# Another order of the stages of a Swin block on all engines of one core

## The chip, the core and the metric

One NeuronCore of a Trainium2 chip: TensorE (PE; its weight loads are listed as PEld), VectorE (DVE), ScalarE (ACT), GpSimd (POOL), and SyncE (SP), which issues the DMAs of x and of the result. Time is device time in microseconds (us) of one execution; ratios come from executions of both kernels on one chip.

## The reference

A Swin transformer block in fp32 on x of 16 images, 56x56 tokens, 96 channels; windows of 7x7 = 49 tokens, 12 heads of 32, MLP of 384:

```python
x1 = x + window_attention(ln(x, ln1_g, ln1_b))     # rolled by 3, masked, with relative positions
h  = ln(x1, ln2_g, ln2_b)
out = x1 + gelu(h @ w_mlp1 + b_mlp1) @ w_mlp2 + b_mlp2
# window_attention: qkv = x @ w_qkv; softmax(q k^T / sqrt(32) + pos + mask) v, then @ w_out + b_out
```

## The kernel before

The image is cut into 128 blocks: one row of eight windows of one image, 392 tokens, handled as four pairs of windows (98 tokens each). Every engine runs its own list of stages once a step; step s works on several blocks at once (a stage with s - 1 works on the block before). The lists are the five functions named step, one an engine (lines 283, 398, 510, 744, 962), and run_steps (line 87) passes them: nine steps written out ahead (s = -3 to 5), a hardware loop of 29 turns with four steps each, and the rest written out behind. The last instruction of a turn jumps back to the first, 28 times. An engine takes its instructions strictly in the order of its list; between engines there are semaphores alone. So the order written in the lists is the schedule, and where the step is cut decides which stage stands first in the loop.

PE's stages, with their matmuls per call (each has its own weight load): qk_chunk, v_pair and up_chunk multiply 97 rows of fp32r in three passes (3 matmuls; hi and lo parts, line 813); hT_block and h2T_block transpose normed rows (4, fp32); scores multiplies q by k for one pair, 48 small matmuls of 32 rows to 49 columns, in four row groups; transpose_probs turns half of the probabilities of a pair (3, of 113x113); probs_times_v has 48 of 49 rows to 32 columns; project (6) and down_block (24) use the full array in fp32. A step has 503 matmuls on PE.

Between scores and transpose_probs of a pair lies the softmax: add_bias, maximum (DVE), subtract_max (POOL), exponential (ACT), softmax_sum, reciprocal (DVE), divide (POOL). ACT copies what PE makes out of PSUM (take_qk, take_v, take_pT, take_oT, the upper halves of hT and h2T). The query/key tile qk_ps, the value tile v_ps, the half transposition's pT_ps and the MLP's up_ps are one PSUM bank each, so every chunk waits until the one before has been copied; for instance

```python
def qk_chunk(b, n):
    if n == 0: eng.wait_ge(hT_ready, b.count(1, 1))
    else:      eng.wait_ge(qk_ready, b.count(2 * CH, n))   # ACT's copy of chunk n - 1
```

The MLP goes through up_chunk 0 to 2 (PE), square and tanh (ACT), tanh_argument and gelu (DVE), down_block (PE) and result (DVE).

Of the kernel before, what the change touches and what calls it, by code (L numbers as in the profile page):

```python
# [105 lines left out]
def build_swin_block(nc, x, w_qkv, pos_emb, w_out, b_out, ln1_g, ln1_b, ln2_g, ln2_b,  # L106
                     w_mlp1, b_mlp1, w_mlp2, b_mlp2, identity, reverse, mask, out):
    with ExitStack() as ctx:
# [157 lines left out]
        @block.sync  # L266
        def _(eng):
            @stage
            def load(b):

                if some(n := (b - 4).count(PAIRS, PAIRS)):
                    eng.wait_ge(x1_ready, n)
                eng.dma_start(x_in[:, b.ring(4)].rearrange("p a n -> p (a n)"),
                              x[bass.ds(b.count(1), 1)].rearrange("a p n -> (a p) n")).then_inc(x_loaded[b.ring(4)], 16)

            @stage
            def store(b):

                eng.wait_ge(result_ready, b.count(1, 1))
                eng.dma_start(out[bass.ds(b.count(1), 1)].rearrange("a p n -> (a p) n"),  # L280
                              x1[:, b.ring(4)].rearrange("p a n -> p (a n)")).then_inc(stored[b.ring(4)], 16)

            def step(s):
                store(s - 3)
                load(s + 3)
                if (s + 3).is_block(0):

                    load_rest(eng)

            run_steps(eng, step)  # L290

            for i in range(4):
                eng.wait_ge(stored[i], 16 * (BLOCKS // 4))
# [3 lines left out]
        def _(eng):  # L297
# [72 lines left out]
            @stage  # L370
            def scale_2(b):

                eng.wait_ge(rstd2_done, b.count(2, 2))
                scale(xhat2, rstd2, xhat2_ready)

            @stage
            def bias_x1(b):

                eng.wait_ge(xhat2_ready, b.count(1, 1))
                add_row(x1[:, b.ring(4)], b2_sb, x1b_ready)  # L380

            @stage
            def subtract_max(b, p):

                eng.wait_ge(max_ready, b.count(PAIRS, p + 1))
                at = s_sb[:, p].rearrange("q b c (w j) -> q (b c w) j", w=2)
                eng.tensor_tensor(at, at, s_max[:, p].unsqueeze(2).broadcast_to([SPAN, HEADS, TOK]),  # L387
                                  ALU.subtract).then_inc(shifted, 1)

            @stage  # L390
            def divide(b, p):

                eng.wait_ge(rec_ready, b.count(PAIRS, p + 1))
                eng.tensor_tensor(probs[:, p].rearrange("q h w j -> q (h w) j")[:, :, 0:TOK],  # L394
                                  s_sb[:, p].rearrange("q b c (w j) -> q (b c w) j", w=2),
                                  s_rec[:, p].unsqueeze(2).broadcast_to([SPAN, HEADS, TOK]), ALU.mult).then_inc(probs_ready, 1)

            def step(s):
                divide(s - 1, 2)
                bias_x1(s - 2)  # L400
                scale_1(s + 1)
                divide(s - 1, 3)
                if s.is_block(0):
                    fill_rest()
                subtract_max(s, 0)
                subtract_max(s, 1)
                divide(s, 0)
                bias_x(s)
                center_1(s + 2)
                divide(s, 1)  # L410
                subtract_max(s, 2)
                center_2(s - 1)
                rstd_2(s - 1)
                scale_2(s - 1)
                subtract_max(s, 3)
                rstd_1(s + 2)

            run_steps(eng, step)

# [2 lines left out]
        def _(eng):  # L422
# [85 lines left out]
                   .then_inc(tanh_ready, 1)  # L508

            def step(s):  # L510
                take_qk(s, 0)
                take_pT(s - 1, 0, 0)
                take_oT(s - 2, 3)
                square(s - 3, 2)
                take_qk(s, 1)
                take_pT(s - 1, 0, 1)
                take_v(s - 1, 3)
                tanh(s - 3, 2)
                take_qk(s, 2)
                exponential(s - 1, 2)  # L520
                take_oT(s - 1, 0)
                take_qk(s, 3)
                take_qk(s, 4)
                if (s - 2).is_block(0):
                    w1_upper()
                h2T_upper(s - 2)
                take_pT(s - 1, 1, 0)
                exponential(s - 1, 3)
                take_qk(s, 5)
                take_pT(s - 1, 1, 1)  # L530
                take_v(s, 0)
                square(s - 2, 0)
                take_pT(s - 1, 2, 0)
                take_v(s, 1)
                take_oT(s - 1, 1)
                tanh(s - 2, 0)
                take_pT(s - 1, 2, 1)
                take_v(s, 2)
                exponential(s, 0)
                square(s - 2, 1)  # L540
                take_pT(s - 1, 3, 0)
                hT_upper(s + 1)
                take_oT(s - 1, 2)
                tanh(s - 2, 1)
                take_pT(s - 1, 3, 1)
                exponential(s, 1)

            run_steps(eng, step)

# [2 lines left out]
        def _(eng):  # L552
# [189 lines left out]
                eng.tensor_tensor(at, up_ps[0:ROWS, 0:PAIRS * DIM], at, ALU.add).then_inc(result_ready, 1)  # L742

            def step(s):
                statistics1(s + 2)
                maximum(s - 1, 3)
                result(s - 3)
                reciprocal(s - 1, 2)
                if (s - 2).is_block(0):
                    w1_lower()  # L750
                h2T_lower(s - 2)
                residual(s - 1, 0)
                softmax_sum(s - 1, 3)
                reciprocal(s - 1, 3)
                if s.is_block(0):
                    add_pos()
                    scale_w1()
                add_bias(s, 0)
                tanh_argument(s - 2, 0)
                maximum(s, 0)  # L760
                gelu(s - 2, 0)
                add_bias(s, 1)
                statistics2(s - 1, 0)
                residual(s - 1, 1)
                maximum(s, 1)
                softmax_sum(s, 0)
                tanh_argument(s - 2, 1)
                reciprocal(s, 0)
                await_statistics1(s + 2)
                hT_lower(s + 1)  # L770
                aggregate1(s + 2)
                gelu(s - 2, 1)
                residual(s - 1, 2)
                add_bias(s, 2)
                softmax_sum(s, 1)
                reciprocal(s, 1)
                maximum(s, 2)
                tanh_argument(s - 2, 2)
                statistics2(s - 1, 1)
                residual(s - 1, 3)  # L780
                statistics2(s - 1, 2)
                variance1(s + 2)
                if (s + 2).is_block(0):
                    split_wqkv()
                statistics2(s - 1, 3)
                await_statistics2(s - 1)
                gelu(s - 2, 2)
                aggregate2(s - 1)
                variance2(s - 1)
                add_bias(s, 3)  # L790
                softmax_sum(s, 2)

            run_steps(eng, step)


        @block.tensor
        def _(eng):
# [162 lines left out]
                last.then_inc(proj_made, 1)  # L960

            def step(s):
                qk_chunk(s, 1)
                transpose_probs(s - 1, 0, 1)
                project(s - 2, 3)
                qk_chunk(s, 2)
                scores(s - 1, 3)
                probs_times_v(s - 1, 0)
                qk_chunk(s, 3)
                down_block(s - 3)  # L970
                qk_chunk(s, 4)
                h2T_block(s - 2)
                transpose_probs(s - 1, 1, 0)
                project(s - 1, 0)
                qk_chunk(s, 5)
                transpose_probs(s - 1, 1, 1)
                v_pair(s, 0)
                up_chunk(s - 2, 0)
                if s.is_block(0):
                    pos_and_w1_row()  # L980
                scores(s, 0)
                transpose_probs(s - 1, 2, 0)
                v_pair(s, 1)
                probs_times_v(s - 1, 1)
                transpose_probs(s - 1, 2, 1)
                scores(s, 1)
                v_pair(s, 2)
                project(s - 1, 1)
                transpose_probs(s - 1, 3, 0)
                up_chunk(s - 2, 1)  # L990
                v_pair(s, 3)
                hT_block(s + 1)
                probs_times_v(s - 1, 2)
                scores(s, 2)
                transpose_probs(s - 1, 3, 1)
                project(s - 1, 2)
                qk_chunk(s + 1, 0)
                transpose_probs(s, 0, 0)
                probs_times_v(s - 1, 3)
                up_chunk(s - 2, 2)  # L1000

            run_steps(eng, step)

# [57 lines left out]
```

## Time and profile before

| | |
|---|---|
| median of 3 runs | 2954.39 us (2952.11 to 2956.7) |
| profiled execution | 2954.04 us, span 2952.2 us |
| mean granted TensorE clock | 0.964 |
| PE busy | 2807.4 us, 95% of the span, 64394 matmuls |
| PEld busy | 2532.3 us, 86% |
| DVE / ACT / POOL busy | 74% / 66% / 71% |
| DMA | 49.24 MB, mean 17 GB/s |

Busy time is the time in which an engine ran at least one instruction; matmuls overlap, so 95% on PE says that it nearly always had one under way, not that it ran at its peak. The chain that ended last (next section but one) says which engine the end waited for. The granted clock is a share of 2.4 GHz; 0.5 is 1.2 GHz.

### The profile page before, as it was taken

How to read it: one execution, taken by the hardware profiler on the slowest of the kernel's cores; microseconds unless marked ns; L12 is line 12 of the kernel's file. 1: busy time of each engine (PE TensorE's matmuls, PEld its weight loads, DVE VectorE, ACT ScalarE, POOL GpSimd, SP SyncE). 2: the span in 40 equal slices, each digit the busy share in tenths (PEclk: the TensorE clock that was granted, in tenths of full speed). 3: DMA queues.
4: the chain of work that ended last, by engine and by line, in shares of the span. 5: the costliest groups of instructions: out<-in, count | busy, mean ns of one | idle time of the engine just before them, and what ended most of it. 6: DMA issues, size and time to landing. Idle time of an engine off the chain costs nothing.

```text
span 2952.2 us, 154534 instructions
## 1 busy us (share of the span) xinstructions
PE 2807.4 (95%) x64394; PEld 2532.3 (86%) x64394; DVE 2192.7 (74%) x6028; ACT 1940.9 (66%) x4357; POOL 2103.3 (71%) x2059
## 2 busy tenths in 40 slices
PE   7999999999999999999999999999999999999997
PEld 5988888888888888888888898888988889888896
DVE  4887777777777777787777777777777778777785
ACT  3766666666667666676666676666666667666775
POOL 4777667777677666777777776766776677777774
PEclk9999999999999999999999999999999999999999
DMA  1000000000000000000000000000000000000000
GB/s 29 16 18 18 15 16 16 18 16 16 16 18 17 16 15 18 18 16 17 17 16 16 18 17 16 15 16 18 17 15 16 18 16 17 16 17 17 15 17 11
DMA packets 31662, 49.24 MB, mean 17 GB/s; under 512 B 5554, under 2 KB 30980, under 8 KB 31076
## 3 DMA queue, kind: packets, MB, share of 16 engines
q1 hardware_dynamic: 30740, 39.34, 4.5%
q8 instruction: 568, 9.31, 1.4%
q10 hardware_dynamic: 336, 0.44, 0.1%
q14 instruction: 18, 0.15, 0.0%
HBM read 20.51 MB, written 19.27 MB: 13 GB/s over the span
## 4 chain that ended last, share of the span: by engine, by line
PE 94%; issue 4%; DVE 1%; SPq 0%; ACT 0%; POOL 0%; DMA 0%; DVEq 0%; ACTq 0%
PE qk_ps L816 18%; PE pT_ps L927 13%; PE s_ps L913 13%; PE o_ps L945 11%; PE v_ps L816 10%; PE o_ps L958 10%; PE up_ps L894 10%; PE up_ps L816 8%; PE v_ps L866 1%; PE qk_ps L826 1%; SPq L249 0%; DMA x_in<-in_x 0%; SPq L261 0%; DVE gT L733 0%; POOL rstd L368 0%
## 5 line engine op out<-in xcount | busy, mean ns | idle before, releaser
L387 POOL TENSOR_TENSOR s_sb<-s_sb,s_max 113x588 f32<-113x588 f32 x512 | 601.4, 1175 | 358.6 <-DVE s_max L656 348.8
L394 POOL TENSOR_TENSOR probs<-s_sb,s_rec 113x588 f32<-113x588 f32 x512 | 602.5, 1177 | 153.8 <-DVE s_rec L669 140.7
L927 PE MATMUL pT_ps<-ident,probs 113*113 113x113 f32 x3072 | 519.3, 279 | 0.5 <-ACT pT L483 0.3
L483 ACT ACTIVATE pT<-pT_ps 113x294 f32<-113x294 f32 x1024 | 422.1, 412 | 137.1 <-PE pT_ps L927 134.8
L648 DVE TENSOR_TENSOR s_sb<-s_ps,bias_sb 113x588 f32<-113x588 f32 x512 | 392.2, 766 | 159.9 <-PE s_ps L913 158.0
L927 PEld LDWEIGHTS pT_ps<-ident,probs 113*113 113x113 f32 x3072 | 423.6, 181 | 31.1 <-ACT pT L483 0.6
L816 PE MATMUL qk_ps<-hT_lo,wqkv_hi 97*128 97x400 f32 x768 | 348.9, 454 | 99.2 <-issue 88.0
L913 PEld LDWEIGHTS s_ps<-k_sb,q_sb 32*49 32x49 f32 x24576 | 343.4, 123 | 106.9 <-issue 83.2
L457 ACT ACTIVATE q_sb<-qk_ps 128x400 f32<-128x400 f32 x384 | 194.8, 507 | 360.6 <-PE qk_ps L816 349.9
L913 PE MATMUL s_ps<-k_sb,q_sb 32*49 32x49 f32 x24576 | 411.2, 210 | 7.0 <-issue 6.8
L662 DVE TENSOR_REDUCE s_sum<-s_sb 113x12 f32<-113x588 f32 x512 | 388.1, 758 | 20.8 <-ACT s_sb L474 20.7
L656 DVE TENSOR_REDUCE s_max<-s_sb 113x12 f32<-113x588 f32 x512 | 379.9, 742 | 0.1
L958 PE MATMUL o_ps<-wout_sb,oT 128*98 128x96 f32 x3072 | 365.9, 257 | 13.9 <-issue 13.6
L474 ACT ACTIVATE s_sb<-s_sb 113x588 f32<-113x588 f32 x512 | 355.3, 694 | 0.8 <-POOL s_sb L387 0.7
L958 PEld LDWEIGHTS o_ps<-wout_sb,oT 128*98 128x98 f32 x3072 | 336.4, 174 | 20.7 <-issue 19.0
L945 PE MATMUL o_ps<-pT,v_sb 49*32 49x49 f32 x24576 | 347.7, 212 | 1.2 <-DVE x L680 0.9
L945 PEld LDWEIGHTS o_ps<-pT,v_sb 49*32 49x32 f32 x24576 | 279.8, 107 | 74.4 <-issue 33.9
L467 ACT ACTIVATE v_sb<-v_ps 113x384 f32<-113x384 f32 x512 | 252.1, 492 | 132.1 <-PE v_ps L816 113.5
L314 POOL TENSOR_TENSOR xhat<-x,mv 98x384 f32<-98x384 f32 x128 | 106.4, 832 | 292.1 <-DVE mv L594 292.1
L894 PEld LDWEIGHTS up_ps<-w_sb,gT 128*98 128x98 f32 x3072 | 306.9, 177 | 8.5 <-DVE gT L733 4.9
L894 PE MATMUL up_ps<-w_sb,gT 128*98 128x96 f32 x3072 | 306.1, 259 | 4.2 <-DVE gT L733 4.2
L460 ACT ACTIVATE k_sb<-qk_ps 128x400 f32<-128x400 f32 x384 | 194.0, 505 | 174.6 <-PE qk_ps L816 166.9
(74 smaller groups left out, 5615.4 us busy)
## 6 DMA issues: line engine op xcount, KB each, us to landing
x_in<-in_x SPq DMA_DIRECT2D x128, 147.0 KB
out<-x SPq DMA_DIRECT2D x128, 147.0 KB
wqkv_raw<-in_w_qkv ACTq DMA_DIRECT2D x1, 432.0 KB, 5.9
w_raw<-in_w_mlp SPq DMA_DIRECT2D x2, 144.0 KB
bias_sb<-in_mask SPq DMA_DIRECT2D x1, 173.0 KB
wout_sb<-in_w_out SPq DMA_DIRECT2D x1, 144.0 KB
pos_sb<-in_pos_emb SPq DMA_DIRECT2D x7, 1.3 KB
ident<-in_identity SPq DMA_DIRECT2D x1, 64.0 KB, 2.6
```

Of the source, the lines that this page charges most:

```text
L387: eng.tensor_tensor(at, at, s_max[:, p].unsqueeze(2).broadcast_to([SPAN, HEADS, TOK]), ALU.subtract).then_inc(shifted, 1)
L394: eng.tensor_tensor(probs[:, p].rearrange("q h w j -> q (h w) j")[:, :, 0:TOK], s_sb[:, p].rearrange("q b c (w j) -> q (b c w) j", w=2), s ...
L483: eng.activation(pT[:, p % 2, CH * half:CH * half + CH].rearrange("q c h i -> q (c h) i"), pT_ps[0:SPAN, 0:CH * 128].rearrange("q (c i) -> ...
L648: eng.tensor_tensor(s_sb[:, p], s_ps[0:SPAN, :, 0:CH * ROWS].rearrange("q b (c m) -> q b c m", c=CH), bias_of(b, p).unsqueeze(1).unsqueeze ...
L656: eng.tensor_reduce(s_max[:, p], s_sb[:, p].rearrange("q b c (w j) -> q (b c w) j", w=2), AX_X, ALU.max)\
L662: eng.tensor_reduce(s_sum[:, p], s_sb[:, p].rearrange("q b c (w j) -> q (b c w) j", w=2), AX_X, ALU.add)\
L816: last = eng.matmul(dst, stationary[i], moving[j], start=(n == 0), stop=(n == 2))
L894: last = eng.matmul(up_ps[0:ROWS, DIM * a:DIM * a + DIM], gT[:, f, ROWS * a:ROWS * a + ROWS], w2_sb[:, f], start=(f == 0), stop=(f == CH - 1))
L913: last = eng.matmul(s_ps[out_row:out_row + TOK, r // 2, col:col + TOK], q_sb[rows, b.ring(2), c, p, w, 0:TOK], k_sb[rows, b.ring(2), c, p, ...
L927: last = eng.transpose(pT_ps[0:SPAN, 128 * j:128 * j + SPAN], probs[:, p, CH * half + j].rearrange("q w j -> q (w j)")[:, 0:SPAN], ident[0 ...
L945: last = eng.matmul(o_ps[32 * r:32 * r + 32, w, TOK * c:TOK * c + TOK], v_sb[keys, b.ring(2), p, dims:dims + HEAD_DIM], pT[keys, p % 2, CH ...
L958: last = eng.matmul(o_ps[0:ROWS, 0, Y_COLS:Y_COLS + DIM], oT[:, p % 2, c].rearrange("q w i -> q (w i)"), wout_sb[:, c], start=(c == 0), st ...
```

## The change

The five lists get another order, and the cut between steps moves: some stages stand in the list of the next step, with s lowered by one. The stages themselves, their tiles, buffers and waits are the same. On PE:

```diff
             def step(s):
+                up_chunk(s - 3, 2)
                 qk_chunk(s, 1)
+                probs_times_v(s - 2, 3)
+                transpose_probs(s - 1, 0, 0)
+                qk_chunk(s, 2)
+                project(s - 2, 3)
+                scores(s - 1, 3)
                 transpose_probs(s - 1, 0, 1)
-                project(s - 2, 3)
-                qk_chunk(s, 2)
-                scores(s - 1, 3)
-                probs_times_v(s - 1, 0)
                 qk_chunk(s, 3)
                 down_block(s - 3)
                 qk_chunk(s, 4)
+                probs_times_v(s - 1, 0)
                 h2T_block(s - 2)
                 transpose_probs(s - 1, 1, 0)
+                qk_chunk(s, 5)
                 project(s - 1, 0)
-                qk_chunk(s, 5)
                 transpose_probs(s - 1, 1, 1)
                 v_pair(s, 0)
                 up_chunk(s - 2, 0)
...
                 transpose_probs(s - 1, 2, 0)
                 v_pair(s, 1)
                 probs_times_v(s - 1, 1)
-                transpose_probs(s - 1, 2, 1)
                 scores(s, 1)
                 v_pair(s, 2)
+                transpose_probs(s - 1, 2, 1)
                 project(s - 1, 1)
-                transpose_probs(s - 1, 3, 0)
                 up_chunk(s - 2, 1)
                 v_pair(s, 3)
                 hT_block(s + 1)
+                transpose_probs(s - 1, 3, 0)
                 probs_times_v(s - 1, 2)
                 scores(s, 2)
                 transpose_probs(s - 1, 3, 1)
+                qk_chunk(s + 1, 0)
                 project(s - 1, 2)
-                qk_chunk(s + 1, 0)
-                transpose_probs(s, 0, 0)
-                probs_times_v(s - 1, 3)
-                up_chunk(s - 2, 2)
```

On SP the load of block s + 3 comes ahead of a store, which is now that of block s - 2. On POOL:

```diff
             def step(s):
+                divide(s - 1, 1)
+                center_2(s - 2)
+                rstd_2(s - 2)
+                scale_2(s - 2)
+                subtract_max(s - 1, 3)
                 divide(s - 1, 2)
-                bias_x1(s - 2)
+                rstd_1(s + 1)
                 scale_1(s + 1)
                 divide(s - 1, 3)
...
                 subtract_max(s, 0)
                 subtract_max(s, 1)
+                bias_x1(s - 2)
                 divide(s, 0)
-                bias_x(s)
                 center_1(s + 2)
-                divide(s, 1)
+                bias_x(s + 1)
                 subtract_max(s, 2)
-                center_2(s - 1)
-                rstd_2(s - 1)
-                scale_2(s - 1)
-                subtract_max(s, 3)
-                rstd_1(s + 2)
```

ACT's list now begins with take_pT(s - 2, 3, 0), tanh(s - 3, 1), take_oT(s - 2, 2), exponential(s - 1, 1), take_pT(s - 2, 3, 1), take_qk(s, 0), which were the end of its list and the first of the next; further on take_v(s, 1) comes ahead of take_pT(s - 1, 2, 0), and tanh(s - 2, 0) ahead of take_oT(s - 1, 1). DVE's list begins with residual(s - 1, 0) and ends with

```diff
+                reciprocal(s, 2)
+                maximum(s, 3)
+                statistics1(s + 3)
+                result(s - 2)
...
+                h2T_lower(s - 1)
```

which were its beginning; within the list aggregate1 comes ahead of hT_lower, gelu(s - 2, 2) ahead of residual(s - 1, 3), and add_bias(s, 3) between statistics2(s - 1, 3) and aggregate2(s - 1).

## Rows read from the trace of the kernel before

**Rows 1.** The page: engines' shares of the chain that ended last; code packets.

```profile
q8 instruction: 568, 9.31, 1.4%
...
PE 94%; issue 4%; DVE 1%; SPq 0%; ACT 0%; POOL 0%; DMA 0%; DVEq 0%; ACTq 0%
```

**Rows 2.** Waits of PE: who, for what; us in total, times, longest us.

```profile
PE qk_ps L816 <- issue: 88.0, 28, 3.8
...
PE o_ps L958 <- issue: 13.6, 27, 0.7
```

**Rows 3.** Timeline of PE at one jump: start us, us, engine, line, op, tiles.

```profile
1415.83 0.45 PE L816 MATMUL up_ps<-h2T_lo,w_hi 97*128 97x392 f32 x1
...
1419.64 0.70 PE L816 MATMUL qk_ps<-hT_lo,wqkv_hi 97*128 97x400 f32 x1 [2.99 <-issue]
```

**Rows 4.** Windows behind two jumps: stretch, us, busy per engine, PEclk, DMA, GB/s.

```profile
1419.64:1429.80 10.16, 10.16 (x134) 9.39 (x135) 4.43 (x17) 3.73 (x8) 4.74 (x5) 0.50 0.07 18
...
1511.65:1515.00 3.35, 3.35 (x14) 3.31 (x15) 0.40 (x4) 1.72 (x4) 0.00 (x0) 0.50 0.02 5
```

**Rows 5.** Timeline of PE in one step at full clock, first rows of stages.

```profile
1444.98 0.35 PE L816 MATMUL qk_ps<-hT_lo,wqkv_hi 97*128 97x400 f32 x1
...
1445.55 0.46 PE L927 MATMUL pT_ps<-ident,probs 113*113 113x113 f32 x3
1445.85 0.68 PE L958 MATMUL o_ps<-wout_sb,oT 128*98 128x96 f32 x6
1446.31 0.45 PE L816 MATMUL qk_ps<-hT_lo,wqkv_hi 97*128 97x400 f32 x1
...
1447.07 0.77 PE L913 MATMUL s_ps<-k_sb,q_sb 32*49 32x49 f32 x48
1447.82 0.66 PE L945 MATMUL o_ps<-pT,v_sb 49*32 49x49 f32 x48
1448.41 0.45 PE L816 MATMUL qk_ps<-hT_lo,wqkv_hi 97*128 97x400 f32 x1
...
1449.08 2.24 PE L894 MATMUL up_ps<-w_sb,gT 128*98 128x96 f32 x24
...
1453.51 0.46 PE L927 MATMUL pT_ps<-ident,probs 113*113 113x113 f32 x3
1453.74 0.42 PE L816 MATMUL v_ps<-wqkv_lo,hT_hi 97*128 97x384 f32 x1
...
1454.35 0.34 PE L816 MATMUL up_ps<-h2T_lo,w_hi 97*128 97x392 f32 x1
...
1455.66 0.55 PE L927 MATMUL pT_ps<-ident,probs 113*113 113x113 f32 x3
1455.98 0.42 PE L816 MATMUL v_ps<-wqkv_lo,hT_hi 97*128 97x384 f32 x1
...
1456.68 0.68 PE L945 MATMUL o_ps<-pT,v_sb 49*32 49x49 f32 x48
1457.29 0.55 PE L927 MATMUL pT_ps<-ident,probs 113*113 113x113 f32 x3
1457.77 0.77 PE L913 MATMUL s_ps<-k_sb,q_sb 32*49 32x49 f32 x48
1458.46 0.44 PE L816 MATMUL v_ps<-wqkv_lo,hT_hi 97*128 97x384 f32 x1
...
1460.48 0.34 PE L816 MATMUL v_ps<-wqkv_lo,hT_hi 97*128 97x384 f32 x1
...
1461.00 0.50 PE L826 MATMUL qk_ps<-ident,xhat 98*96 98x98 f32 x4
```

**Rows 6.** Rate of the DMA from 1413 to 1429 us, 40 slices of 0.4 us.

```profile
GB/s 0 0 41 0 0 0 0 0 0 0 41 0 0 0 0 0 0 0 41 0 0 0 0 0 0 0 0 88 207 81 0 0 41 0 0 0 0 0 0 0
```

**Rows 7.** Timeline of weight loads: the stop ahead of a projection.

```profile
1030.85 0.59 PEld L958 LDWEIGHTS o_ps<-wout_sb,oT 128*98 128x98 f32 x6 [0.33 <-issue]
```

**Rows 8.** The page, costliest groups: ACT's copy of a query chunk.

```profile
L457 ACT ACTIVATE q_sb<-qk_ps 128x400 f32<-128x400 f32 x384 | 194.8, 507 | 360.6 <-PE qk_ps L816 349.9
```

More of the change, by code:

```diff
@@ L283, in step @@
             def step(s):
-                store(s - 3)
                 load(s + 3)
@@ L288, in step @@
                     load_rest(eng)
+                store(s - 2)
             run_steps(eng, step)
@@ L510, in step @@
             def step(s):
+                take_pT(s - 2, 3, 0)
+                tanh(s - 3, 1)
+                take_oT(s - 2, 2)
+                exponential(s - 1, 1)
+                take_pT(s - 2, 3, 1)
                 take_qk(s, 0)
-                take_pT(s - 1, 0, 0)
-                take_oT(s - 2, 3)
                 square(s - 3, 2)
                 take_qk(s, 1)
+                take_oT(s - 2, 3)
+                tanh(s - 3, 2)
+                take_v(s - 1, 3)
+                take_pT(s - 1, 0, 0)
+                take_qk(s, 2)
                 take_pT(s - 1, 0, 1)
-                take_v(s - 1, 3)
-                tanh(s - 3, 2)
-                take_qk(s, 2)
+                take_qk(s, 3)
                 exponential(s - 1, 2)
+                take_qk(s, 4)
                 take_oT(s - 1, 0)
-                take_qk(s, 3)
-                take_qk(s, 4)
                 if (s - 2).is_block(0):
@@ L532, in step @@
                 square(s - 2, 0)
+                take_v(s, 1)
                 take_pT(s - 1, 2, 0)
-                take_v(s, 1)
+                tanh(s - 2, 0)
                 take_oT(s - 1, 1)
-                tanh(s - 2, 0)
+                take_v(s, 2)
                 take_pT(s - 1, 2, 1)
-                take_v(s, 2)
                 exponential(s, 0)
                 square(s - 2, 1)
-                take_pT(s - 1, 3, 0)
                 hT_upper(s + 1)
[L543 to L546, printed above, removed]
             run_steps(eng, step)
@@ L744, in step @@
             def step(s):
[L745 to L751, printed above, removed]
                 residual(s - 1, 0)
                 softmax_sum(s - 1, 3)
-                reciprocal(s - 1, 3)
                 if s.is_block(0):
@@ L758, in step @@
                 add_bias(s, 0)
+                reciprocal(s - 1, 3)
+                statistics2(s - 1, 0)
                 tanh_argument(s - 2, 0)
@@ L761, in step @@
                 gelu(s - 2, 0)
+                await_statistics1(s + 2)
                 add_bias(s, 1)
-                statistics2(s - 1, 0)
+                aggregate1(s + 2)
                 residual(s - 1, 1)
@@ L767, in step @@
                 tanh_argument(s - 2, 1)
+                hT_lower(s + 1)
                 reciprocal(s, 0)
-                await_statistics1(s + 2)
-                hT_lower(s + 1)
-                aggregate1(s + 2)
                 gelu(s - 2, 1)
+                add_bias(s, 2)
                 residual(s - 1, 2)
-                add_bias(s, 2)
-                softmax_sum(s, 1)
-                reciprocal(s, 1)
                 maximum(s, 2)
@@ L779, in step @@
                 statistics2(s - 1, 1)
+                statistics2(s - 1, 2)
+                softmax_sum(s, 1)
+                gelu(s - 2, 2)
+                reciprocal(s, 1)
                 residual(s - 1, 3)
-                statistics2(s - 1, 2)
+                statistics2(s - 1, 3)
+                await_statistics2(s - 1)
+                add_bias(s, 3)
+                aggregate2(s - 1)
+                variance2(s - 1)
                 variance1(s + 2)
@@ L784, in step @@
                     split_wqkv()
[L785 to L790, printed above, removed]
-                softmax_sum(s, 2)
+                softmax_sum(s, 2)
+                reciprocal(s, 2)
+                maximum(s, 3)
+                statistics1(s + 3)
+                result(s - 2)
+                if (s - 1).is_block(0):
+                    w1_lower()
+                h2T_lower(s - 1)
             run_steps(eng, step)
```

## Prediction, made before the changed kernel was run

> **What bounds the kernel now.** I read the chain of waits first: 94% of it is PE, 4% is "issue" (time in which PE waited for nothing that the profile shows), 1% DVE and nothing to speak of on ACT and POOL [rows 1]. So this is a TensorE kernel: whatever the four other queues do is free until it makes PE wait, and a new order is worth what it changes on PE. The list of waits then says where those 4% sit: PE stood 28 times, 88.0 us in all, ahead of a query/key chunk for "issue", and 27 times, 13.6 us, ahead of a projection [rows 2]. The four-step loop body is passed 29 times, so it jumps back 28 times: the first row is that jump. The timeline at one jump shows it: the last up chunk runs out, and the next chunk starts after 2.99 us of nothing [rows 3]. The windows behind two jumps show the second cost: TensorE's granted clock is 0.50 (1.2 GHz of 2.4) for 10.16 us behind the one and for 3.35 us behind the other [rows 4]. So a turn of four steps is PE's own work, one jump, one slow stretch behind it and a stop or two.
>
> **The change, part by part.** No instruction is added or removed and no tile changes; the stages stand in another order, and the step's cut is elsewhere.
>
> *Shapes on PE.* I call R the fp32r chunks (query/key, value, up), F the other full-array stages (both transposes of rows, the probability transposes, project, down), S the scores and V the probabilities times v. Going round a step I count 14 changes between full array, S and V before, and 14 after. What differs is which: the new step has R to V twice more, S to F, V to F and V to S once more each, F to R twice more; it has V to R twice less, and F to F, R to S, F to V, S to V and R to F once less each. Prices, from starts of neighbouring rows [rows 5]:
> - R into V: v chunk 0.70 us ahead of V against 0.61 ahead of an up chunk, 0.09. F into R: the same 0.61 against 0.52 behind an up chunk, 0.09. S (or V) into F: half transposition 0.32 against 0.23, 0.09. Two of each: +0.54 us a step.
> - F into F: 0.30 against 0.23, 0.07. V into R: 0.67 against 0.57, 0.10, twice. R into S: 0.76 less 0.57 less the 0.09 of entry, 0.10. F into S or V: 0.48 against 0.32, 0.16. S into V: 0.75 against 0.69, 0.06. Together -0.59.
> - R into F and V into S show no extra in these rows: 0.
>
> Sum -0.05 us a step, x128 = -6 us. Ten entries read to 0.01 leave it anywhere from -0.10 to 0: -13 to 0 us.
>
> The Trainium skill (TensorEngine Tiling (Array Packing), Key Properties) says that changing the tiling mode drains TensorE. By that count, 14 against 14, the new order would be worth nothing here; the rows agree that a change costs, but price it from 0 to 0.16 us by direction, so the -6 us stands on them.
>
> *The turn's edge.* This is where I expect the time to go. The loop used to end with the up chunk 2 and begin with query/key chunk 1. Now it ends with project and begins with up chunk 2, query/key chunk 1, V of pair 3. Three consequences.
>
> (a) Cover of the jump. While PE's front end fetches the jump's target, the matmuls already queued still run: up passes of 0.18 us each before (a chunk of three takes 0.52 to 0.57), projection matmuls of 0.46/6 = 0.08 now [rows 5]. With three of them queued that covers 0.3 us less; bounds 0 (as much is left) and 0.45 (nearly nothing of the last stage is left of the 0.82 that the up chunk covered, rows 3). I take 0.28: x28 = +8 us, 0 to +13.
>
> (b) A code packet's edge behind the jump. The code comes in 568 packets of 16 KB [rows 1], some 250 instructions of PE each. In the rate of the DMA over 0.4 us slices each packet is a 41: one at 1417.0, 2.6 us before PE restarts, the next only at 1420.2 to 1420.6, that is 0.6 to 1.0 us after the restart [rows 6]. So only one packet is asked for ahead. The stop at the projection is always at one place [rows 2, 7]: counted from the turn's first instruction it is the 3005th, and 3005 = 190 + 11 x 256. I read that as a packet's edge, with edges at 190, 446 and so on; other stops, inside scores, fall on the same grid. The new order moves one V (96 loads and matmuls), one half transposition (6), one up chunk (6) and their waits from ahead of the loop into it. Its first instruction then lies 111 places earlier in the code, and the first edge is 45 instructions into the turn instead of 190. PE gets there through an up chunk, a query/key chunk and a third of V. At half clock a chunk takes about 1.1 us, so about 2.6 us after the restart. The second packet, at 0.6 to 1.0 us, is of use some 2.5 us later (as the first was: 1417.1 to 1419.64), at 3.1 to 3.5. That is a new stop of 0.5 to 0.9 us; I take 0.65: x28 = +18 us. Bounds: 0 if the clock is lower or the packet earlier, 1.4 if most of this runs at full clock: 0 to +39.
>
> The Trainium skill (Runtime: NRT & Kernel Launch, Instruction fetch mechanics) agrees that a taken branch breaks the sequential prefetch. It also gives PE a buffer of 128 KiB, eight such blocks; by that, stops at a fixed place in straight code would not occur and +18 would be 0. The trace speaks against it: 27 stops, and one packet at a time [rows 2, 6].
>
> (c) A useless packet. The last edge in the turn is now 32 instructions ahead of the jump (144 before), so the packet of the code behind the loop may be under way when the target's is asked for. The longest of the 28 gaps is 3.8 us against a mean of 88.0/28 = 3.1 [rows 2]; at worst each jump pays 0.7, +20 us. I take a third, +7.
>
> *Stops inside the turn.* 13.6 us ahead of projections [rows 2]. Packet edges now fall at other stages, and V1 beside S1 is as dense as V2 beside S2. I leave it as it is, -14 to +14.
>
> *The clock behind the jump.* Which of the two stretches of rows 4 a turn gets depends on what runs next, and that changes. Each costs half its length: 1.7 or 5.1 us. From a mix half way, all short or all long is -48 or +48 us; I take 0, since the new stages behind the jump hold chunks (dense) and a V with a stop (thin).
>
> *The other queues.* SP puts the load ahead of the store; POOL moves the bias rows and the second layer norm; ACT and DVE move copies, tanh and the two statistics. Every distance from a scores stage to its transposition on PE gets longer or stays, so the softmax chain has more room. Shorter gets query/key chunk 0 to chunk 1: it held a transposition, V and an up chunk, and holds a projection and an up chunk. Cost 0 while ACT takes the copy at once; its price is among the rivals.
>
> **Sum** against the profiled execution, 2954.04 us (span 2952.2; the median of the runs is 2954.39, the same to 0.02%): -6 + 8 + 18 + 7 = +27, 2981 us.
>
> **The rivals.**
> - *Shapes alone.* Eight packets ahead, or edges elsewhere than I counted: the edge costs what it cost. 2954 - 6 = 2948. For it: the shape prices are the only part with plain rows. Against it: rows 6 and 7.
> - *The clock comes back early.* Faster. Up chunk and query/key chunk run straight behind the jump, and the clock returns after the short stretch in nearly every turn; the stops at projections go as well. 2954 - 6 - 36 (three quarters of 48) - 14 + 8 = 2906. It decides from the point where two thirds of the turns show the short stretch; then it outweighs the +27. For it: the short stretch exists [rows 4] with the same work behind it. Against it: V and its stop now lie in that stretch.
> - *A copy is late.* From the start of chunk 0's last pass to chunk 1 there are now 0.19 + 0.46 + 0.61 = 1.26 us on PE by the rows of such stages [rows 5]; the pass's own 0.35, the copy of 507 ns [rows 8] and some 0.1 of hand-over need 0.95. If ACT is held by one instruction of the copy's length, PE stops 0.2 us a step: 2954 - 6 + 26 + 8 = 2982, the same size as my forecast, and it would show as a wait on ACT.
>
> **How the numbers follow.** Forecast (the edge) 0.50, its own range 2960 to 3010; shapes alone 0.20; clock back early 0.15; late copy 0.15. A difference under 0.2%, 6 us, can't be told from none. Faster by more: the early clock 0.15 and half of shapes alone 0.10, 0.25. Same: the other half 0.10 and the low tail of the forecast 0.03, 0.13. Slower: 0.47 + 0.15 = 0.62. The range 2925 to 3020 leaves out a tenth at each end: most of the early clock below, all terms at their upper bounds above.
>
> **What would show it.** The timeline behind a jump: a gap of about 3.3 us ahead of an up chunk (a); a second idle time "issue" of half a microsecond or more inside the first V of the turn (b); if that is missing, (b) is wrong. The mean granted clock: higher than before means the early clock. PE's list of waits: ACT or DVE with more than a few us means a late copy. Between jumps, a full-clock step shorter by some 0.05 us shows the shapes. A time under 2948 would make the forecast wrong in sign.

## The result and the profile after

The changed kernel takes 2989.4 us (median of 4 runs, 2979.93 to 2994.3) against 2954.43 (2952.11 to 2956.7) for the kernel before: ratio 1.0115 [1.0088, 1.0141], slower by about 1.2%. The profiled execution took 2979.93 us, its span 2978.1 us, 25.9 us more than the span before, at a mean granted clock of 0.963 (before 0.964). It is the fastest of the four; between the medians there are 35.0 us, and the sums below are held against the 25.9.

The page of the changed kernel: code packets, and the shares of the chain that ended last.

```profile
q8 instruction: 574, 9.40, 1.4%
...
PE 93%; issue 5%; DVE 1%; ACT 0%; SPq 0%; POOL 0%; DMA 0%; DVEq 0%; ACTq 0%
```

"issue" has grown by one point against [rows 1], and the count of packets by 6. PE itself is busy for less (2787.5 us against 2807.4). So the loss is time in which PE had nothing to start, and the waits of PE in the changed kernel name the places (us in total, times, longest us):

```profile
PE up_ps L816 <- issue: 67.5, 28, 3.4
PE o_ps L945 <- issue: 35.9, 28, 1.8
PE s_ps L913 <- issue: 32.2, 65, 0.8
PE pT_ps L927 <- issue: 16.5, 29, 0.7
```

The first row is the jump, now ahead of an up chunk: 2.41 us a turn where it was 3.14 [rows 2]. The second is new: 1.28 us in each of the 28 turns, in probs_times_v. The last two are stops in scores and half transpositions, 48.7 us; before, the stops inside the turn were the projection's 13.6 us [rows 2] and 6.8 in scores. The timeline of PE at one jump of the changed kernel (start, us, engine, line, operation, tiles, idle time before):

```profile
1518.97 0.30 PE L913 MATMUL s_ps<-k_sb,q_sb 32*49 32x49 f32 x8 [0.36 <-issue]
1519.20 0.55 PE L927 MATMUL pT_ps<-ident,probs 113*113 113x113 f32 x3
...
1520.17 0.68 PE L958 MATMUL o_ps<-wout_sb,oT 128*98 128x96 f32 x6
1523.27 0.44 PE L816 MATMUL up_ps<-h2T_lo,w_hi 97*128 97x392 f32 x1 [2.41 <-issue]
...
1524.66 0.39 PE L945 MATMUL o_ps<-pT,v_sb 49*32 49x49 f32 x10
1526.37 0.78 PE L945 MATMUL o_ps<-pT,v_sb 49*32 49x49 f32 x38 [1.31 <-issue]
```

Ten matmuls of the first V are done, then nothing for 1.31 us. The rate of the DMA in the same stretch, 1517 to 1533 us in slices of 0.4 us, shows when packets come (41 is one packet), and the window behind the restart shows the clock (stretch, us, busy of PE, PEld, DVE, ACT, POOL, granted clock, DMA, GB/s):

```profile
GB/s 0 0 0 0 0 0 0 0 0 41 0 0 0 0 0 0 41 0 0 0 0 0 0 0 0 0 0 41 0 0 0 0 0 0 0 0 111 261 45 0
...
1524.38:1531.21 6.83, 5.52 (x111) 4.62 (x109) 2.78 (x8) 2.76 (x7) 1.17 (x1) 0.50 0.01 2
```

The jump's packet comes at 1520.6 to 1521.0, the second at 1523.4 to 1523.8, some 0.1 to 0.5 us after the restart; V goes on at 1526.37, at least 2.5 us after that packet began. In all 28 turns V goes on 1.2 to 1.6 us after the second packet has ended, by the packets' records (mean 1.38). As in [rows 6], one packet comes at a time. The slow stretch is 6.83 us in 26 of 28 turns and 10.24 in two, where [rows 4] show 10.16 and 3.35.

### The profile page after: what moved, and what is told of

Its sections match the earlier page's. It is cut to its first block, busy times and chain, and to the rows that moved or that the text cites. A ratio compares the mean times of both kernels' runs of the same rounds, so it can differ in the third digit from the quotient of the medians.

```text
span 2978.1 us, 154767 instructions
## 1 busy us (share of the span) xinstructions
PE 2787.5 (94%) x64394; PEld 2503.7 (84%) x64394; DVE 2221.8 (75%) x6028; ACT 1917.6 (64%) x4357; POOL 2106.4 (71%) x2059
## 4 chain that ended last, share of the span: by engine, by line
PE 93%; issue 5%; DVE 1%; ACT 0%; SPq 0%; POOL 0%; DMA 0%; DVEq 0%; ACTq 0%
PE qk_ps L816 16%; PE pT_ps L927 14%; PE s_ps L913 13%; PE o_ps L945 11%; PE v_ps L816 10%; PE o_ps L958 9%; PE up_ps L894 9%; PE up_ps L816 8%; PE v_ps L866 2%; PE qk_ps L826 1%; SPq L249 0%; DMA x_in<-in_x 0%; DVE h_arg L722 0%; SPq L261 0%; ACT h_arg L502 0%
## 5 line engine op out<-in xcount | busy, mean ns | idle before, releaser
L927 PE MATMUL pT_ps<-ident,probs 113*113 113x113 f32 x3072 | 535.6, 284 | 16.6 <-issue 16.5
L913 PE MATMUL s_ps<-k_sb,q_sb 32*49 32x49 f32 x24576 | 427.4, 211 | 33.3 <-issue 32.2
L927 PEld LDWEIGHTS pT_ps<-ident,probs 113*113 113x113 f32 x3072 | 407.1, 183 | 46.4 <-issue 13.5
L662 DVE TENSOR_REDUCE s_sum<-s_sb 113x12 f32<-113x588 f32 x512 | 387.4, 757 | 37.5 <-ACT s_sb L474 29.1
L945 PE MATMUL o_ps<-pT,v_sb 49*32 49x49 f32 x24576 | 358.1, 214 | 35.9 <-issue 35.9
L958 PEld LDWEIGHTS o_ps<-wout_sb,oT 128*98 128x98 f32 x3072 | 354.2, 173 | 12.2 <-ACT oT L494 2.2
L816 PE MATMUL qk_ps<-hT_lo,wqkv_hi 97*128 97x400 f32 x768 | 334.6, 436 | 12.9 <-DVE hT_lo L631 7.8
L680 DVE TENSOR_TENSOR x<-o_ps,x_in 98x96 f32<-98x96 f32 x512 | 132.0, 258 | 223.9 <-PE o_ps L958 219.5
L502 ACT ACTIVATE h_arg<-up_ps 128x392 f32<-128x392 f32 x384 | 191.2, 498 | 162.9 <-PE up_ps L816 156.8
L894 PEld LDWEIGHTS up_ps<-w_sb,gT 128*98 128x98 f32 x3072 | 288.0, 168 | 7.1 <-DVE gT L733 3.4
L894 PE MATMUL up_ps<-w_sb,gT 128*98 128x96 f32 x3072 | 288.8, 251 | 2.8 <-DVE gT L733 2.8
```

Of the source, the lines that this page charges most:

```text
L662: eng.tensor_reduce(s_sum[:, p], s_sb[:, p].rearrange("q b c (w j) -> q (b c w) j", w=2), AX_X, ALU.add)\
L816: last = eng.matmul(dst, stationary[i], moving[j], start=(n == 0), stop=(n == 2))
L894: last = eng.matmul(up_ps[0:ROWS, DIM * a:DIM * a + DIM], gT[:, f, ROWS * a:ROWS * a + ROWS], w2_sb[:, f], start=(f == 0), stop=(f == CH - 1))
L913: last = eng.matmul(s_ps[out_row:out_row + TOK, r // 2, col:col + TOK], q_sb[rows, b.ring(2), c, p, w, 0:TOK], k_sb[rows, b.ring(2), c, p, ...
L927: last = eng.transpose(pT_ps[0:SPAN, 128 * j:128 * j + SPAN], probs[:, p, CH * half + j].rearrange("q w j -> q (w j)")[:, 0:SPAN], ident[0 ...
L945: last = eng.matmul(o_ps[32 * r:32 * r + 32, w, TOK * c:TOK * c + TOK], v_sb[keys, b.ring(2), p, dims:dims + HEAD_DIM], pT[keys, p % 2, CH ...
```

## The experiments

Times are medians; the kernel before ran on the same chip for each ratio. Two quantities are used throughout. The **edge** is the place of the first packet boundary in the turn, counted in PE instructions from the jump's target: 190 before, 45 after. What a slow clock costs is (0.996 less the mean clock) times the span, since 0.996 is the mean clock of a straight list (a_one below).

**1. Shifting the code.** Instructions put ahead of PE's first stage move every boundary against the turn. NOPs came first (a_pad111 on the changed kernel, b_pad170 on the old):

```diff
+            for _ in range(111):          # 170 in b_pad170
+                eng.nop(nofuse=True)
             eng.wait_ge(qkv_loaded, 16 * QKV_LOADS)
```

> The changed kernel, with 111 NOPs at the head of PE's list (passed once, while PE waits for the weights), so that the loop's code lies 111 places later and the packets' edges fall 190 instructions into a turn, as before, instead of 45. Packet theory: the stop inside the first V of a turn (35.9 us in 28 turns) is gone from the list of waits, the stops inside scores change place, and the time falls by 30 to 50 us from the changed kernel's 2989, to 2940 to 2960. Rival, the order itself (denser V and S, later copies): the stops stay where they are in the order and the time stays at 2980 to 2995.

> The kernel before, with 170 NOPs at the head of PE's list, so that a packet's edge falls some 20 instructions into a turn, in the projection behind chunk 1. Packet theory: PE stops there for about 1 us in each of 28 turns, and the time rises by 20 to 45 us, to 2975 to 3000, with no change of the order. Rival, the order itself: 2954 within 6 us.

Measured: 1.0151 [1.0123, 1.018] and 1.0006 [0.9984, 1.0028]. Both are repeats of the kernels that they were made from: the first jump stands at the same instruction number in the trace as without the NOPs, so these left nothing in PE's stream, and the stops stayed (V 29.1 us in a_pad111). They say nothing on the theory.

Matmuls of one column do stay:

```diff
                            start=True, stop=True).then_inc(row_made, 1)
+            for _ in range(56):
+                eng.matmul(up_ps[0:1, 0:1], norm_sb[:, 1:2], wqkv_raw[:, 0:1], start=True, stop=True)
             eng.wait_ge(ident_loaded, 16)
```

> The changed kernel with 56 one-column matmuls (56 weight loads, 56 matmuls, a result that is overwritten) on PE ahead of its wait for the identity, while it idles: 112 real instructions ahead of the loop, so that an edge falls some 190 instructions into a turn. The 111 NOPs of the earlier try left no instruction in PE's stream, the edges stood where they were, so this is the first real shift. Packet theory: the stop inside the first V of a turn goes (about 1 us in each of 28 turns), stops inside scores move; ratio to the kernel before falls from 1.012 to 1.015 to between 0.993 and 1.006. Rival, the order itself: it stays at 1.010 or more.

> The kernel before with 85 such matmuls, 170 instructions: an edge falls some 20 instructions into a turn, in the projection behind query/key chunk 1, which PE reaches about 2 us after a restart, a second packet being of use at 2.9 to 3.5 us. Packet theory: a new stop of about 1 us ahead of or inside that projection in each turn, ratio 1.008 to 1.018. Rival, the order itself: 1.000 within 0.003.

Both were aimed wrong: each such matmul stands as two in the trace (x64506 against x64394 for 56 of them), with two weight loads, so it shifts the code by four instructions and not two. a_mm56 has its edge at 77 and ran in 1.0011 [0.9997, 1.0025]; b_mm85 has its edge at 106 and ran in 0.9864 [0.9841, 0.9887], where a loss was expected. A few matmuls at the start of the program, and nothing else, took the whole loss from the new order and 1.4% from the old one. Waits of PE in a_mm56, the first two rows:

```profile
PE up_ps L818 <- issue: 84.5, 28, 3.5
...
PE o_ps L947 <- issue: 12.0, 21, 1.2
```

The V's stop is a third of what it was, and the stops in scores are gone; but the gap at the jump has grown to 3.02 us a turn, and the slow stretch is 10.24 us in 12 turns (6.83 in the rest). (Lines are shifted by two.)

**2. The same edges for both orders.** With four instructions for each matmul, 36 of them put the old order's edge to 46, where the new order has it; 28 put the new order's to 189, where the old one has it; 49 put it to 105.

> The old order with 36 one-column fp32 matmuls on PE ahead of its first stage. Each takes four instructions in the stream (two weight loads, two matmuls), so the loop lies 144 instructions later and the first packet edge behind the jump moves from instruction 190 of the turn to 46, where the new order has it (45). Theory, that the place of the edge sets the loss: a stop of 0.8 to 1.4 us in the first scores stage of every turn, packets' edges elsewhere in the turn on another grid (0 to +28 us); ratio to the kernel before 1.006 to 1.022. Rival, that the order of the stages itself loses the time: 0.997 to 1.003.

> The new order with 28 such matmuls, 112 instructions: the first edge moves from 45 to 189, where the old order has it. Theory, that the place of the edge sets the loss: no stop in the first V behind the jump (-36 us), the gap at the jump stays near 2.4 us (-20 against before), shapes -10, the stops inside the turn by the new grid anything from 0 to +28; ratio to the kernel before 0.990 to 1.001. Rival, that the order loses the time: 1.009 to 1.014.

> The new order with 49 such matmuls, 196 instructions: the first edge at 105, where the old order with 85 of them had it and ran in 0.9864 of the kernel before. Theory, place of the edge: 0.978 to 0.992, without a stop in the first V. Rival, that what is good for one order is chance for the other: 1.000 or above.

| edge | old order, ratio to the kernel before | new order |
|---|---|---|
| 45 / 46 | 1.0099 [1.0074, 1.0124] (b_mm36) | 1.0115 [1.0088, 1.0141] (the change) |
| 105 / 106 | 0.9864 [0.9841, 0.9887] (b_mm85) | 0.9868 [0.984, 0.9896] (a_mm49) |
| 189 / 190 | 1 (the kernel before) | 0.9852 [0.9828, 0.9876] (a_mm28) |

At equal edges the new order is never measurably slower than the old; moved by 112 instructions, it goes from 1.0115 to 0.9852. So the change's loss comes with the place of its code, not with its order. That it is 1.5% faster at 189 is not the order alone, since the old order stands there with its stops inside the turn; at 105 and 106, where both orders have matmuls ahead, the two are equal. One thing limits the reading by edges: the two kernels without matmuls ahead also have stops inside the turn (48.7 and 20.4 us), the others next to none (below). Of the step from 1.0115 to 0.9852, some 78 us, the V's stop is 35.9 and those stops are 46.6. All three ratios lie in, or for a_mm28 below, what the theory of the edge expected. But in b_mm36 the mechanism is another than the stop in scores that was expected. Its waits of PE, and its timeline at one jump:

```profile
PE qk_ps L818 <- issue: 113.5, 28, 4.5
...
1060.43 0.34 PE L818 MATMUL up_ps<-h2T_hi,w_hi 97*128 97x392 f32 x1
1064.87 0.70 PE L818 MATMUL qk_ps<-hT_lo,wqkv_hi 97*128 97x400 f32 x1 [4.09 <-issue]
...
1067.50 0.68 PE L818 MATMUL qk_ps<-hT_lo,wqkv_hi 97*128 97x400 f32 x1
...
1068.78 1.25 PE L915 MATMUL s_ps<-k_sb,q_sb 32*49 32x49 f32 x48
```

No stop stands in scores: at half clock the old order reaches its edge 3.9 us after the restart (1068.78 less 1064.87), later than the second packet is of use. The gap is what grew, to 4.05 us a turn from 3.14. The rate of the DMA in b_mm36 (1058 to 1074 us, slices of 0.4) shows why, and the window behind the jump what follows:

```profile
GB/s 0 0 0 0 0 41 0 41 0 0 0 0 0 0 0 0 0 0 41 0 0 0 0 0 0 0 0 45 157 188 4 12 12 0 0 0 0 0 0 0
...
1064.56:1074.80 10.24, 9.93 (x132) 9.17 (x133) 4.52 (x17) 3.73 (x8) 4.27 (x5) 0.50 0.07 18
```

Two packets stand two slices apart behind the branch at 1060.0: that of the code behind the loop and that of the jump's target. In the packets' records of 26 of the 28 turns the first starts 0.4 to 0.7 us after the branch, and the target's then takes 2.00 us on average; in the kernel before, where the useless one came 1.4 to 2.0 us ahead of the branch in 24 turns, it takes 1.26. The restart comes 4.86 us after the branch against 3.92. This is the collision of step (c), in nearly every turn: 113.5 - 88.0 = 25.5 us. And the slow stretch is 10.24 us in 23 turns; the mean clock 0.952 against 0.964 is another 35 us.

In a_mm28 the stops are gone, its waits of PE:

```profile
PE up_ps L818 <- issue: 72.6, 28, 2.9
...
PE s_ps L915 <- issue: 2.1, 10, 0.2
```

and a_mm49 keeps 11.0 us in V, in 15 turns, where the theory had expected none.

**3. The cut alone.** a_cut has the new cyclic order on PE, but the turn begins where the old one's stages stood: the four stages stand at the end of the list.

```diff
             def step(s):
-                up_chunk(s - 3, 2)
-                qk_chunk(s, 1)
-                probs_times_v(s - 2, 3)
-                transpose_probs(s - 1, 0, 0)
                 qk_chunk(s, 2)
...
                 project(s - 1, 2)
+                up_chunk(s - 2, 2)
+                qk_chunk(s + 1, 1)
+                probs_times_v(s - 1, 3)
+                transpose_probs(s, 0, 0)
```

> The changed kernel with PE's step cut elsewhere: up chunk 2, query/key chunk 1, V of pair 3 and the half transposition stand at the end of the list instead of its beginning, so PE passes the same stages in the same order, but a turn begins with query/key chunk 2 and edges fall about 182 instructions into a turn. Packet theory: no stop behind the jump, 2940 to 2965. Rival, the order itself: 2980 to 2995. It also shows what covers the jump: with a V and a half transposition ahead of the branch, a gap near 3 us, if the cover is what is left in PE's queue.

Measured: 2951.78 us, 1.0046 [1.0025, 1.0066]. About 60% of the loss goes. Its waits of PE:

```profile
PE qk_ps L816 <- issue: 99.0, 28, 4.0
PE pT_ps L927 <- issue: 15.5, 46, 0.8
PE v_ps L816 <- issue: 13.1, 29, 0.7
PE s_ps L913 <- issue: 7.5, 17, 0.6
```

The V's 35.9 us are gone, the gap is 3.54 us a turn (a half transposition and the end of a V now run out while the jump's target is fetched, 0.5 us of work where the changed kernel has 1.6), and the stops inside the turn are 36.1 us. Against the stages the packets' edges lie here nearly where the changed kernel has them: 182 instructions behind this target are 293 behind the other, which is 45 + 256 less 8.

**4. The old PE list among the new lists** (b_pe_a_rest): all engines but PE take the new order.

> The order before on PE, the new order on the four other engines. Packet theory: nothing on PE moves, so the time of the kernel before, 2954 within 8 us. Rival, the other engines' order makes PE wait: 2965 or more, with ACT or DVE in PE's list of waits.

Measured: 3595.09 us, 1.2228 [1.2194, 1.2262], where the rival had expected 2965 or more, with ACT among PE's waits, and the theory no change. The waits of PE say why:

```profile
PE pT_ps L927 <- ACT pT L483: 340.0, 384, 2.4
PE qk_ps L816 <- issue: 82.8, 28, 3.4
```

384 waits are three a block: ACT's copies stand in the order of the new PE list, and each half transposition waits for one that ACT has put behind other work. The five lists are one schedule. The run settles nothing on the packets, except that the old list's gap (82.8 us) goes with PE's list.

**5. No jump on PE.** a_unroll and b_unroll write PE's list out; the other engines keep their loops. In a_one PE's loop is 29 loops of one pass: the same stages in the turn, a branch at the end of each, and none taken. It was meant to keep the register instructions with which a loop's waits count their steps, but it does not: on PE's sequencer the trace has 29 ALU_OP and no FUSED_REGOPS in a_one, and 2697 and 145 in the changed kernel.

```diff
-            run_steps(eng, step)
+            for s in range(FIRST_STEP, LAST_STEP + 1):
+                step(Block(s))
```

```diff
-            run_steps(eng, step)
...
+            for turn in range(FULL_STEPS // UNROLL):
+                with eng.Fori(turn, turn + 1) as i:
+                    for u in range(UNROLL):
+                        step(Block(FULL_FIRST + u, i))
...
```

> The changed kernel with PE's list written out for all steps, no loop on PE (the other engines keep theirs). No jump, no packet to wait for behind it, no slow stretch: 28 times 2.4 us of gap, 1.3 us of stop and 3.4 us of half a slow stretch, about 200 us less than the changed kernel: 2780 to 2800, ratio 0.94 to 0.95. A turn's stops inside scores stay, on every grid position. Rival (the order itself costs): its ratio is 0.01 or more above that of the unrolled kernel before.

> The kernel before with PE's list written out for all steps. 28 times 3.1 us of gap and 3.6 us of half a slow stretch less: 2755 to 2775, ratio 0.935 to 0.945. Against a_unroll it tells what the order is worth without a jump: -0.08 us a step of shapes (-10 us) and the difference of the stops inside scores; packet theory says the two lie within 15 us, the rival says that the new order is 30 us slower here too.

> The new order with PE's loop written as 29 loops of one pass each: the code of a turn as in the loop, with its register instructions for the waits, but no branch is taken (the other engines keep their loop). It asks why the loop's turn has stops at packet edges and the straight list has none. Theory R, that the register instructions in the turn leave PE's front end less ahead, so that edges show: stops inside scores and transposition as in the new order's turn (some 1.2 to 2.4 us a turn) with no gap and no slow clock behind a jump: 0.943 to 0.962. Rival J, that the stops come from what a taken jump leaves behind: no stops, as in the straight list, 0.929 to 0.938.

Measured: a_unroll 2731.16 us, 0.9329 [0.9307, 0.935]; b_unroll 2737.86 us, 0.9351 [0.9329, 0.9372]; a_one 2732.41 us, 0.9304 [0.9278, 0.9331]. Both written-out lists are faster than expected; the stops inside the turn, which were expected to stay in a_unroll, are gone with the rest. The shares of the chain in a_one:

```profile
PE 98%; DVE 1%; ACT 0%; SPq 0%; POOL 0%; issue 0%; DMA 0%; DVEq 0%; ACTq 0%
```

"issue" has gone from 5% to 0: no gap, no stop, and (mean clock 0.996) no slow stretch. One reading follows: without jumps the new order is faster than the old by 6.7 us (2737.86 - 2731.16), and that is the order's own worth. A second was intended and does not follow. a_one has no stop (0.2 us in all), but it lacks the register instructions too, so theory R is not tested. Nor is rival J shown: the first stops of both kernels stand ahead of the first jump (below). The gap and the slow stretch stand at the jump itself; what takes away the stops inside the turn, the missing jump, the missing register instructions or other places of the edges, stays open. a_unroll and a_one beat the kernel before by 6.7 to 7%.

**Whether the parts add up.** The span less that of the same order without a jump (2730.9 us new, 2738.8 old), against gap, stops and clock from the waits and the mean clock:

| kernel | over the straight list | gap | stops | clock | sum |
|---|---|---|---|---|---|
| before | 213.4 | 88.0 | 20.4 | 94.5 | 203 |
| after | 247.2 | 67.5 | 84.6 | 98.3 | 250 |
| a_cut | 210.5 | 99.0 | 36.1 | 79.4 | 215 |
| a_mm28 | 168.7 | 72.6 | 2.1 | 98.6 | 173 |
| b_mm36 | 232.8 | 113.5 | 0.4 | 130.8 | 245 |
| b_mm85 | 143.7 | 80.7 | 1.5 | 57.7 | 140 |
| a_mm49 | 166.2 | 66.6 | 11.0 | 98.5 | 176 |
| a_mm56 | 198.6 | 84.5 | 12.4 | 114.3 | 211 |

The sums meet the spans within 13 us, so these three terms account for the cost of the loop, and nothing large is missing. Closer than that they can't be held: the kernel before took from 2931.87 to 2954.43 us in the sets of runs that these kernels come from.

## Why the prediction came out near, and which steps missed

The time is inside the range and 0.3% above the forecast, and the likeliest case was the right one: the loss is at the turn's edge. But the sum came out near because errors of both signs cancelled.

- **Shapes, -6: held as a sum.** The straight lists differ by 6.7 us; no run prices a single direction. The Trainium skill (TensorEngine Tiling (Array Packing), Key Properties) has a drain at each change of mode; by the count of changes alone it would have been 0, and the sum of the prices by direction from [rows 5] met the measurement.
- **(a) Cover of the jump, +8: wrong sign.** The gap fell by 20.5 us. The step supposed that three matmuls of the last stage are queued when the front end goes to the target. The branch of this turn is recorded at 1519.25, that is at the start of the last three stages in the timeline above, and the target's packet starts 1.5 us later: the half transposition, three passes of a chunk and six projection matmuls all run behind it, 1.6 us of work, where the kernel before had 0.8. Restart minus branch is the same (3.96 against 3.92 us on average); what grew is the cover. Small matmuls don't empty sooner if there are more of them queued. The order alone does not set the gap either: the same order with matmuls ahead has 2.38 to 3.02 us a turn (a_mm49, a_mm28, a_mm56).
- **(b) The edge behind the jump, +18: place right, size half of what it was.** 35.9 us. (190 + 11 x 256 is 3006, one more than the 3005 that the prediction counted; the place held all the same.) PE reached the edge sooner than reckoned: the clock was still full over most of the up and query/key chunks (0.19 us a pass in the timeline; the slow stretch begins 1.1 us after the restart), so V began 1.39 us after the restart instead of 2.2. The upper bound, 1.4 us a turn for full clock, is nearly what came true (1.28). That the packet sets it: V goes on 1.2 to 1.6 us after the packet's end in every turn, and so it does in all 21 stops of a_mm56 and all 15 of a_mm49; the stop shrinks with the edge moved to 77 (12.0 us) and 105 (11.0), and is absent at 189; in b_mm36, which gets to its edge after 3.9 us, there is none.
- **(c) The useless packet, +7: right in kind.** In the changed kernel a packet starts within 0.5 us behind the branch in 6 of 28 turns, and these restart after some 4.5 us instead of 3.8, about 4 us in all. But the kernel before has the same in 4 of 28 turns (4.5 against 3.8 us), so the change added some 1.5 us and not 7, and these lie inside the gap of 67.5. Its full price stands in b_mm36, 25.5 us, a little above the +20 of the bound.
- **Stops inside the turn, 0 with ±14: missed.** 48.7 us against 20.4, +28, twice the bound. The step left them as they were, because packets' edges would fall on stages as dense as before. What PE waits for there is its code: all 40 such stops in the kernel before and all 88 in the changed one (over 0.1 us, more than 8 us behind a branch) end 1.2 to 1.6 us after a code packet has ended, as V does, and of PE's other starts in these stretches 8 to 9% fall into that interval. Where an edge falls against the stages fits what is known of them: a_cut, with nearly the changed kernel's places, keeps 36.1 us, and the five kernels with matmuls ahead, which have other places, keep at most 2.1. No place was run twice for one order with and without matmuls, so this is argued and not shown. In both kernels the stops begin with about the 8130th PE instruction, inside the first turn and ahead of any jump, so a taken jump is not needed for them. Why the straight lists have next to none is open: they have no register instructions, so that a step is 1023 PE instructions in a_unroll and 1044 in the changed kernel's loop, and their edges fall on other places.
- **The clock, 0: held, by luck.** 98 us against 94 by the mean clock; by the lengths of the slow stretches 7.1 us a turn against 7.2. The lengths did change: from a mix of 3.41 us (10 turns), 6.83 (5) and 10.24 (13) to nearly always 6.83. What sets them isn't shown; over the kernels longer gaps tended to go with longer slow stretches (4.05 us with 10.24, 2.9 in b_mm85 with 3.41 in 20 turns), but the new order has 2.41 with 6.83.
- **The rivals.** "Shapes alone" is what the straight lists show, not the loop. "The clock comes back early" did not happen here, but b_mm85 is this case: short stretches in most turns, and 1.4% faster. "A copy is late" did not: no row of PE on ACT exceeds 2.7 us in the changed kernel.

The sum by what was measured: -6.7 - 20.5 + 35.9 + 28.3 = +37, against 25.9 in the spans. Of the difference up to 18 us are half of V's stop: it lies in the slow stretch, so that this half is counted in the stops and in the clock.

The Trainium skill (Runtime: NRT & Kernel Launch, Instruction fetch mechanics) has a taken branch break the prefetch: a_one, with the branch not taken, agrees, as gap and slow clock are gone. The same section gives PE a buffer of 128 KiB, refilled in blocks of 16 KiB, which would be eight: the straight lists, with 511 or 512 packets and under 1 us of stops, do not speak against it; the stops inside the loops' turns, each ended by one late packet, do. Behind a jump the rows of both kernels show the second packet only after the restart, and the changed kernel's a stop of 1.28 us when PE gets there first.

## What to carry to other kernels

Where a loop's chain of waits has "issue" on the bottleneck engine, compare two orders only at equal places of the code's boundaries, or without the jump: here moving the same code by some hundred instructions was worth up to 2.6%, and the order itself 0.2% in the straight lists. By these rows: put work that takes long in time for few instructions (wide chunks) first behind a jump, keep the boundary of a packet out of the last instructions ahead of it, and queue as much work as there is behind the branch. If the program can hold it, write the bottleneck engine's list out: that was worth 6.7 to 7% here, more than any order. And count a kernel's instructions in its trace before reading its time: three kinds of test kernel here did not hold what they were written to hold (NOPs that left nothing, matmuls that counted double, loops of one pass without their register instructions).

## What the runs showed of the hardware

- A turn's jump costs in three ways, by this kernel's rows: 2.4 to 4.05 us of gap, 3.4 to 10.24 us at half clock behind it, and a stop of up to 1.8 us if PE reaches the second packet's code sooner than about 2.5 us after that packet started (it goes on 1.2 to 1.6 us after the packet's end).
- Inside the loop's turns too every stop of PE for "issue" ends 1.2 to 1.6 us after a code packet has ended: 40 of 40 in the kernel before, 88 of 88 in the changed one.
- A packet of the code behind the loop that is under way when the target's is asked for makes this take 2.00 us instead of 1.26, and the restart 0.9 us later (b_mm36).
- A NOP on PE without a wait left no instruction in the stream, and an fp32 matmul of one column stands as two matmuls with a weight load each.
- A loop of one pass left 29 ALU_OP on PE's sequencer where the loop of 29 turns left 2697: it is no copy of the loop without its jump.
